# Second expert weights as TensorE's moving operand: read through a register instead of from a copy

**Profile.** The page is one execution under the profiler, slowest core; times in us unless marked ns, Lnnn a source line. Parts: engine busy times, 40 slices in busy tenths (PEclk is TensorE's granted clock), DMA queues, the critical chain, the costliest instruction groups (busy, mean ns, idle before and its releaser), DMA issues.

```text
span 922.3 us, 24078 instructions
## 1 busy us (share of the span) xinstructions
PE 805.7 (87%) x6244; PEld 687.5 (75%) x6244; DVE 621.1 (67%) x2437; ACT 546.5 (59%) x2177; POOL 422.7 (46%) x848
## 2 busy tenths in 40 slices
PE   6999999999999999999999999998753499999920
PEld 5888888888887888887888787767532489999920
DVE  3745777777777777877777777778764455555535
ACT  5486767676776676776666676656511266666610
POOL 3012455445556445556545555544553144444420
PEclk9899999999999999999999999989865699999965
DMA  6410000000000000000000000000440122222236
GB/s 189 125 42 9 8 15 17 17 15 14 14 17 21 17 14 14 15 17 21 15 14 11 11 14 14 11 14 11 144 107 12 49 61 63 63 61 62 63 108 186
DMA packets 44417, 39.11 MB, mean 42 GB/s; under 512 B 10706, under 2 KB 38220, under 8 KB 44236
## 3 DMA queue, kind: packets, MB, share of 16 engines
q1 hardware_dynamic: 34296, 23.91, 8.9%
q0 software_dynamic: 4352, 8.95, 2.9%
q10 hardware_dynamic: 5664, 5.02, 1.8%
HBM read 25.74 MB, written 12.12 MB: 41 GB/s over the span
## 4 chain that ended last, share of the span: by engine, by line
PE 76%; DVE 11%; issue 5%; DMA 4%; POOL 2%; ACT 2%; DVEq 1%; SPq 0%; POOLq 0%; ACTq 0%
PE bank L682 11%; PE bank L683 9%; PE bank L684 9%; PE bank L855 8%; PE bank L732 8%; PE bank L865 7%; PE bank L705 6%; PE bank L829 5%; PE bank L713 5%; DMA pads<-ye_d 2%; DVE z L1209 1%; DVE raw_x L1120 1%; PE bank L723 1%; PE bank L847 1%; PE bank L756 1%
## 5 line engine op out<-in xcount | busy, mean ns | idle before, releaser
L941 ACT ACTIVATE probs<-bank,neg_top 128x78 f32<-128x78 f32 x512 | 157.9, 321 | 5.5 <-DVE neg_top L1146 4.9
L502 POOL TENSOR_SCALAR var_x<-mv_x 128x1 f32<-128x1 f32 x96 | 33.1, 344 | 269.7 <-DVE mv_x L1125 268.8
L927 ACT ACTIVATE probsT<-bank 78x512 f32<-78x512 f32 x128 | 76.1, 594 | 125.2 <-PE bank L713 125.1
L579 POOL DMA_INDIRECT ye_d<-ye,row_out x72 | 70.3, 977 | 96.5 <-DVE row_out L1388 91.9
L941 ACT ACTIVATION_READ_ACCUMULATOR probs<-bank,neg_top 128x1 f32 x512 | 103.3, 202 | 0.0
L1146 DVE TENSOR_REDUCE neg_top<-bank 128x4 f32<-128x312 f32 x128 | 59.7, 466 | 57.4 <-PE bank L705 56.9
L705 PE MATMUL bank<-G,hT 128*128 128x312 f32 x256 | 93.1, 445 | 0.5 <-ACT G L970 0.5
L732 PE MATMUL bank<-probsT,V 78*64 78x128 f32 x1024 | 85.6, 289 | 1.5 <-ACT V L955 1.1
L855 PE MATMUL bank<-xtT,w_now 128*128 128x128 f32 x576 | 83.0, 288 | 3.7 <-issue 2.0
L682 PE MATMUL bank<-ctxT_hi,A_lo 128*128 128x308 f32 x256 | 83.7, 327 | 1.3 <-DVE ctxT_lo L1213 1.3
L1012 ACT ACTIVATE hbT<-bank,w_now 128x128 f32<-128x128 f32 x288 | 81.7, 373 | 0.5 <-PE bank L855 0.5
(11 more groups left out here) (230 smaller groups left out, 2217.3 us busy)
## 6 DMA issues: line engine op xcount, KB each, us to landing
xt<-xe_d SPq DMA_DIRECT2D x72, 64.5 KB, 1.8
pads<-ye_d ACTq DMA_DIRECT2D x8, 512.0 KB, 4.6
patch<-ctx SPq DMA_DIRECT2D x34, 77.0 KB
rows<-ctx SPq DMA_DIRECT2D x30, 77.0 KB
G<-L_ffn_W SPq DMA_DIRECT2D x1, 2048.0 KB, 8.5
out<-x_res SPq DMA_DIRECT2D x8, 256.0 KB, 3.9
ye_d<-ye,row_out POOLq DMA_INDIRECT x72
G<-L_xattn_Wkv SPq DMA_DIRECT2D x1, 1024.0 KB, 6.4
```

The source lines that it names most:

```text
L927: act.activation(probsT[:, t % 2, :, :].rearrange("p h s -> p (h s)"), PT[0:JN, :], ACT.Copy)\
L941: ins = act.activation(probs[:, s % 3, i, :], SC[s % 2][:, JN * i:JN * i + JN], ACT.Exp, bias=neg_top[:, s % 2, i:i + 1], accum_out=den[:, ...
```

**Old kernel.**

| | before |
|---|---|
| time, median of 3 | 930.37 us (924.65 to 932.58) |
| the profiled execution's own time | 924.12 us |
| its span | 922.3 us |
| mean granted TensorE clock | 0.941 of full speed |
| busy, share of the span | TensorE matmul 87%, weight load 75%, VectorE 67%, ScalarE 59%, GpSimd 46% |

**Reference program.**

```python
def _L1_ffn_ref(x, Wg, W1, b1, W2, b2):     # T = 4096 tokens, D = 128, D_FF = 512, 8 experts
    xs = x.reshape(-1, x.shape[-1])
    gate_logits = xs @ Wg
    weights, sel = jax.lax.top_k(gate_logits, 2)
    weights = jax.nn.softmax(weights.astype(jnp.float32), axis=1).astype(x.dtype)
    h = jax.nn.relu(jnp.einsum('td,edf->etf', xs, W1) + b1[:, None, :])
    out_e = jnp.einsum('etf,efd->etd', h, W2) + b2[:, None, :]
    picked = out_e[sel, tok[:, None]]
    out = jnp.einsum('tk,tkd->td', weights, picked)
    return out.reshape(*B, x.shape[-1])
...
x = x + jnp.tanh(g_ffn[1]) * _L1_ffn_ref(_layernorm(x, axis=-1), ...)
```

**Change tried.** TensorE gets four registers for the experts' numbers of four tiles. At the start of each step it loads the number of tile i from `tile_at` into one of them; the second product of tile i - 2 takes its moving operand from `eW2` at an address worked out from the register filled two steps earlier. VectorE's copy to `w2_now`, and the waits on it, are gone. First weights are copied as before.

```diff
         experts = {e.engine: [e.alloc_register(f"expert_{i}_{j}") for j in range(4)]
-                   for i, e in enumerate((nc.vector,))}
+                   for i, e in enumerate((nc.vector, nc.tensor))}
...
             def tile(i, j, n=TILES):
                 if valid(i, n):
+                    expert(pe, i, j)
                     pe.wait_ge(m["xT_in"], i + 1)
                     pe.wait_ge(m["w1_in"], i + 1)
...
                 if valid(i - 2, n):
+                    e = expert_before(pe, j, 2)
                     pe.wait_ge(m["hbT_in"], i - 1)
-                    pe.wait_ge(m["w2_in"], i - 1)
                     need(pe, m["ye_in"], i - 3)
                     for c in range(FFC):
-                        mm = pe.matmul(bank[6 + j % 2][:, 0:D], hbT[:, (j + 2) % 4, c, :], w2_now[:, j % 2, c, :], start=(c == 0), stop=(c == FFC - 1))
+                        mm = pe.matmul(bank[6 + j % 2][:, 0:D], hbT[:, (j + 2) % 4, c, :], eW2[:, e, c, :], start=(c == 0), stop=(c == FFC - 1))
                     mm.then_inc(m["y_out"], 1)
...
             def tile(i, j, n=TILES):
                 if valid(i + 1, n):
                     take_weight(i + 1, j + 1)
-                if valid(i - 1, n):
-                    e = expert_before(dve, j, 1)
-                    need(dve, m["y_out"], i - 2)
-                    dve.tensor_copy(w2_now[:, (j + 1) % 2, :, :], eW2[:, e, :, :]).then_inc(m["w2_in"], 1)
```

**Predicted.** The prediction took TensorE to bound the expert stage. It added 72 x 0.5 = 36 us for TensorE's load of the expert's number, less 1 us for the freed copy, and forecast 965 us, range 929 to 998 us.

**Effect.** The kernel now needs 0.87% more time.

| | before | after |
|---|---|---|
| time, median of 10 runs each | 927.27 us (924.22 to 932.58) | 936.02 us (933.44 to 938.48) |
| ratio to before | | 1.0087, interval 1.0064 to 1.0111 |
| span of the profiled execution | 922.3 us | 934.5 us |
| first transpose of the expert stage starts | 726.01 us | 728.37 us |
| last sum into `ye` starts | 882.82 us | 894.28 us |

The expert stage is 9.1 us longer, about the 8.75 us by which the median times differ. The profiled executions differ by 12.2 us, mostly because the stage also began 2.4 us later.

What follows compares the result with a forecast made beforehand.

Steps and rivals of the forecast that it cites:

- TensorE bounds the stage: Expert stage: TensorE, busy 39.4 of every 40 us at full clock, sets the pace, about 2.1 us per tile.
- a gap of about 0.2 us: On TensorE, between line 865 and the next line 855, where the new load would stand; already there before the change.
- main line: Expert stage: the load costs 0.5 us per tile, 36 us in all, less 1 for the freed copy; 965 us.
- way to the other side: Expert stage: sequencer runs ahead, hides the load; VectorE's earlier weight copies close half the gap, 7 us less: 923 us.
- Removing the copy of the second weights brings next to nothing: VectorE, expert stage: the removed copy takes 0.42 us per tile, but at most some 0.06 us, 4 us in all, is gained.
- The 1 us that was credited for it: Expert stage: the gain the forecast subtracted for VectorE's freed copy.
- The load shows at 0.3 to 0.9 us, I take 0.5 us per tile: TensorE, head of each step: load not covered by queued matmuls, or outlasting them; 72 x 0.5 = 36 us.
- within 1%: Whole kernel: time changes by no more than 1%; chance 0.18, against 0.75 for slower and 0.07 for faster.
- A second term: TensorE's sequencer, each tile: forming four operand addresses, named as added work but given no time.
- VectorE's price: VectorE's idle time at such a load: 0.35 us between bare takes at the start, 0.83 us per tile before line 1369.
- if queued matmuls cover the load, it costs nothing: TensorE, between line 865 and the next line 855: load hidden at no cost; otherwise it shows at 0.3 to 0.9 us.

**Why the direction was right and the size was not.**

**The main cause.** The kernel got slower by 0.87% (936.0 against 927.3 us) because TensorE's sequencer got two new jobs per tile (the load of the expert's number and the forming of four addresses), and only together are they too much to be hidden. With the load of the expert's number alone the kernel kept its time (ratio 1.0016, interval 0.9988 to 1.0044), with the register addresses alone as well (1.000, 0.9977 to 1.0023). With both, four tiles take 9.04 instead of 8.48 us. The idle time of TensorE ahead of the first product grew from 3.7 to 11.1 us, 6.9 us of it time in which it waited for no other engine that the profile shows; its clock was full (1.00) and its matmuls about as long as before (278 against 275 ns, 287 against 288), so the array is not the cause. That a load and a register address need not meet is shown by a kernel with two loads per tile and no register address, which lost 1.5% (four tiles 9.17 us). That the amount counts is shown by it too, and by a kernel that kept the load and took only one of the four products through the register, which lost 0.33% (8.63 us). The profile does not record the sequencer's own work, so that it is the sequencer is concluded from these runs and not seen.

**"TensorE bounds the stage": half right.** It was busy 39.4 of 40 us, but a busy share near full hid a wait of up to 0.2 us per tile: the step took 2.12 us, and the shortest steps seen take 1.92. In three of four steps its first weight load started 0.06 to 0.08 us after the end of VectorE's copy of the first weights. The prediction saw a gap of about 0.2 us but gave it no cause in its main line; the matmul rows that it read it from show none (one group ends at 802.76 us, the next starts at 802.72), and the weight loads show 0.13 us (802.56 to 802.69). Only its way to the other side tied the gap to VectorE's copies. What was missed is that TensorE had room for one more piece of work per tile: with one load four tiles took 8.51 us, with four register addresses 8.52, against 8.48. That the room is this wait and the time of the matmuls is my reading; no trace shows it.

**"Removing the copy of the second weights brings next to nothing": right.** With that copy gone, and neither load nor register on TensorE, the ratio was 1.0009 (0.9987 to 1.0031), though VectorE's busy time fell from 21.2 to 14.9 us of 40. The copy stood behind the one that TensorE waits for. The 1 us that was credited for it is not there to be measured.

**"The load shows at 0.3 to 0.9 us, I take 0.5 us per tile": this is the term that failed.** The load alone cost 0.6 us in the whole kernel (928.8 against 928.2 us), inside the noise. The whole change measured 8.75 us over 72 tiles, 0.12 us each, by the trace (9.04 - 8.48) / 4 = 0.14 us. So 36 us were forecast and about 9 came; the time lay inside the wide range of 929 to 998 us, but far from the forecast of 965, and in the band "within 1%", which had been given a chance of 0.18. **A second term was put at nothing:** the prediction names the four addresses that TensorE's sequencer has to form and gives them no price. Alone they have none that can be measured (1.000), but beside one load they are nearly the whole loss: four tiles take 8.51 us with the load alone and 9.04 us with both. The kernel got slower, as forecast, but not by the load that was to cause it, so the direction was in part luck.

The error was to carry VectorE's price over. VectorE shows 0.83 us of idle time ahead of each first-weight copy; one load per tile on TensorE lengthened four tiles by 0.03 us (8.51 against 8.48). Why so little of the load shows on TensorE, no run shows: the profile has no row for the load and none for what an engine has queued. The prediction named that case ("if queued matmuls cover the load, it costs nothing") and then took a middle between cover and no cover, where the rows gave a hint: the second product followed the transpose without a gap (0.1 us of idle time in the whole stage), although the program has three waits ahead of it. That the load would be covered in the same way was not to be read from these rows; the run with one load per tile settled it.

No run here isolates the length of one load. VectorE's first two weight takes, 0.79 us from start to start, have one load between them, beside the first copy's 0.43 us.

**What is not settled.** The amount of work is not the whole of it, so a plain sum is not shown. With the load moved behind the first four products, the same instructions cost 1.6% instead of 0.9%, the gaps then ahead of the second product (0.22 us). Why the place counts no run shows. My reading is that at the head of the step the load can pass while TensorE waits for VectorE's copy anyway, which two of four steps of the kernel after still did (0.07 to 0.10 us behind its end), and that behind the first four products it has no such wait to pass in; this was not tried by itself, nor was an earlier copy by VectorE, which would show the pace that TensorE's sequencer alone could hold. How long one address takes is not separated from the waits around it either.

**What to carry to other kernels.**

TensorE's instruction stream had room here for one more piece of sequencer work per step, and each piece tried alone looked free (four steps of 8.51 and 8.52 us against 8.48); price the pieces together, and double one to see how near the edge is (two loads: 9.17 us). Before taking over another engine's price for a register load, measure one load on the engine that is to have it: 0.83 us of idle time ahead of each copy on VectorE became 0.6 us over all 72 tiles, inside the noise, on TensorE. And the engine that was busy 98% here (39.4 of 40 us) still started three of four steps on another's signal; a steady 0.06 to 0.08 us between the end of a copy and the start of a weight load is how that looked, and removing work behind that copy gave nothing back.

**What the hardware showed that was not expected.**

- The costs did not add up linearly, by one trace of each kernel: in four tiles one load cost 0.03 us, a second one 0.66 us more (8.48, 8.51, 9.17); four register addresses cost 0.04 us alone and 0.53 us beside one load.
- Reading the moving operand at an address from a register left the matmul's own length almost as it was: 278 against 275 ns.
- The delay fell on two of the four unrolled steps only. In the kernel after, steps started 1.92, 2.12, 2.48 and 2.52 us apart on average; two of the four still followed VectorE's copy by 0.07 to 0.10 us on average, the other two lagged it by 0.57 and 0.85 us.
